# Rows 26 and 27 take their neighbours by DMA, SyncE issues part of the shifting DMAs, and the last row is done in halves

## What was changed

- Unit 8 (rows 26 and 27) joins the units that take their neighbours by shifting DMAs; its `laplace` product is gone, and `add_near(8)` stands behind `add_x(10)`, which makes y of row 29.
- For units 6, 7 and 8 the third shifting DMA goes from GpSimd's queue to SyncE's, among the stores.
- Row 31's hidden product goes into two PSUM banks by halves, its relu is two activations, and its output product starts on the first half.
- Some loads of x are issued earlier, VectorE's order from unit 8 on is changed, `mix_matrices` goes one unit later, and TensorE reads its expert numbers in steps 4 to 9.

```diff
-LAP_AT = {2: 2, 1: 1}
+LAP_AT = {1: 1}
+X_AT = {2: (1,), 3: (2,), 4: (3,), 5: (4, 5), 6: (6,), 7: (7,)}
+SHIFTED_BY_TWO = (6, 7, 8)
-SHIFTED = [u for u in range(NU) if UNITS[u].start < 26]
+SHIFTED = [u for u in range(NU) if SIZE[u] > 1]
...
+            def shift_down(u):
+                sp.wait_ge(y_done, u + 1)
+                sp.wait_ge(far_done, u - 1)
+                sp.dma_start(near[1:P - 1, u % 2, 1, 0:SIZE[u]], y[2:P, u % YB, 0:SIZE[u]]).then_inc(near_down[u % 2], 16)
...
-                    load_x(b // GROUP - 1)
+                    for g in X_AT[b // GROUP]:
+                        load_x(g)
...
-            load_x(NG - 1)
-            for u in range((B - 20) // GROUP + 1, NU - 1):
+            shift_down(6)
+            store(4)
+            shift_down(7)
+            store(5)
+            shift_down(8)
+            for u in range(6, NU - 1):
                 store(u)
...
-                nc.gpsimd.dma_start(both[1:P - 1, 1], rows[2:P]).then_inc(near_in[k], 16)
+                if u not in SHIFTED_BY_TWO:
+                    nc.gpsimd.dma_start(both[1:P - 1, 1], rows[2:P]).then_inc(near_in[k], 16)
...
-                if t < B:
+                if t < B - 1:
...
+                if t == B - 1:
+                    halves = hT[:, t % NH].rearrange("p (n c) s -> p n (c s)", n=2)
+                    act.wait_ge(h_left_ready, 1)
+                    act.wait_ge(o_done, t - NH + 1)
+                    nc.scalar.activation(halves[:, 0], h_bank[1][:, LEFT], ACT.Relu).then_inc(relu_left_done, 1)
+                    act.wait_ge(h_ready, B)
+                    nc.scalar.activation(halves[:, 1], h_bank[0][:, RIGHT], ACT.Relu).then_inc(relu_done, 1)
...
-                if u == 1:
+                if u == 2:
                     mix_matrices()
...
             add_x(9)
+            points(8)
             neighbours(9)
-            points(8)
+            local_terms(8)
             points(9)
-            local_terms(8)
+            add_near(7)
+            add_x(10)
+            finish(7)
             local_terms(9)
-            add_x(10)
-            add_near(7)
-            finish(7)
+            neighbours(10)
+            points(10)
+            add_near(8)
             finish(8)
             finish(9)
-            neighbours(10)
-            points(10)
             add_x(11)
...
             def out_row(b, acc, e):
-                pe.wait_ge(relu_done, b + 1)
+                if b < B - 1:
+                    pe.wait_ge(relu_done, b + 1)
+                else:
+                    pe.wait_ge(relu_left_done, 1)
                 for c in range(C):
+                    if b == B - 1 and c == C // 2:
+                        pe.wait_ge(relu_done, B)
...
-                if t % 4 == 0 and LEAD <= t < B - 4:
-                    experts.update(numbers(nc, itok_sb, mybir.EngineType.PE, t + 4, t + 8))
+                if LEAD <= t < LEAD + 6:
+                    experts.update(numbers(nc, itok_sb, mybir.EngineType.PE, 4 * t - 8, 4 * t - 4))
```

More of the change, by code:

```diff
@@ L142, in build @@
         relu_done = sem("relu_done")
+        h_left_ready = sem("h_left_ready")
+        relu_left_done = sem("relu_left_done")
         o_done = sem("o_done")
@@ L145, in build @@
         near_in = [sem(f"near_in{i}") for i in range(2)]
+        near_down = [sem(f"near_down{i}") for i in range(2)]
         far_done = sem("far_done")
@@ L449, in add_near @@
             def add_near(u):
-                dve.wait_ge(near_in[u % 2], 48 * (u // 2 + 1))
+                dve.wait_ge(near_in[u % 2], 16 * sum(2 if v in SHIFTED_BY_TWO else 3 for v in range(u % 2, u + 1, 2)))
+                if u in SHIFTED_BY_TWO:
+                    dve.wait_ge(near_down[u % 2], 16 * (SHIFTED_BY_TWO.index(u) // 2 + 1))
                 n = SIZE[u]
@@ L632, in hidden_row @@
                 for c in range(C):
+                    into = h_bank[b % 2]
                     if b == 0 and c == C // 2:
                         pe.wait_ge(slot_dve, slots_by(b, False))
-                    last = nc.tensor.matmul(h_bank[b % 2][:, c * S:(c + 1) * S], w1_slot[:, b % NS, c * P:(c + 1) * P],
+                    if b == B - 1 and c == C // 2:
+                        last.then_inc(h_left_ready, 1)
+                        pe.wait_ge(relu_done, b)
+                    if b == B - 1 and c >= C // 2:
+                        into = h_bank[0]
+                    last = nc.tensor.matmul(into[:, c * S:(c + 1) * S], w1_slot[:, b % NS, c * P:(c + 1) * P],
                                             xT[:, b], start=True, stop=True)
```

## The computation

```python
# x: [32, 128, 128] (row b, s, d); expert e = itok[b]; ALPHA = 2
h = relu(x @ wi.T + 2*(x @ cwa.T) @ cwb.T + 2*(x @ ewa[e].T) @ ewb[e].T)      # 128 -> 512
y = x + h @ wo.T + 2*(h @ coa.T) @ cob.T + 2*(h @ eoa[e].T) @ eob[e].T        # 512 -> 128
lap_x = y[.., d-1] - 2*y + y[.., d+1]      # reflected at the ends
lap_y = y[.., s-1, :] - 2*y + y[.., s+1, :]
out = y + zX[b]*lap_x + zY[b]*lap_y + zR[b]*y*(1 - y)
```

## The kernel as it stood

| | us |
|---|---|
| median of 3 runs (lowest, highest) | 75.17 (74.84, 75.93) |
| profiled execution: time, span | 76.0, 73.9 |
| PE, PEld busy | 69.1, 66.1 |
| DVE busy | 50.3 |
| ACT busy | 36.3 |
| POOL busy | 21.4 |

### Profiler output for the unedited kernel

One profiled execution on the slowest core, in us unless ns is written; L12 is line 12 of the kernel. 1 busy time (PEld: TensorE's weight loads), 2 busy tenths in 40 slices (PEclk: granted clock), 3 DMA queues, 4 the chain that ended last, 5 costly groups with the idle time before them and its releaser, 6 DMA issues. The chain is left out here.

```text
span 73.9 us, 1920 instructions
## 1 busy us (share of the span) xinstructions
PE 69.1 (93%) x630; PEld 66.1 (89%) x630; DVE 50.3 (68%) x146; ACT 36.3 (49%) x73; POOL 21.4 (29%) x43
## 2 busy tenths in 40 slices
PE   5999799999999999999999999999999999996950
PEld 5943699999999999999999999999989999995850
DVE  0039999900430888979783976497979994599980
ACT  0825386633094359336733863395755465455200
POOL 4009688600080044006200710080713562000000
PEclk9999999999999999999999999999999999999999
DMA  1999759799999999999999999999998676020512
GB/s 9 316 356 398 222 190 369 229 303 403 335 344 334 264 288 364 264 350 324 304 309 357 316 296 289 367 277 285 278 333 248 221 218 175 11 71 0 163 49 75
DMA packets 10889, 19.05 MB, mean 258 GB/s; under 512 B 1722, under 2 KB 3002, under 8 KB 10880
## 3 DMA queue, kind: packets, MB, share of 16 engines
q1 hardware_dynamic: 8928, 14.93, 59.5%
q0 software_dynamic: 1376, 3.41, 17.3%
q10 hardware_dynamic: 576, 0.59, 2.3%
HBM read 6.08 MB, written 2.10 MB: 111 GB/s over the span
## 5 line engine op out<-in xcount | busy, mean ns | idle before, releaser
L642 PE MATMUL bank<-w,hT 128*128 x256 | 33.4, 275 | 0.7 <-ACT hT L350 0.7
L635 PE MATMUL bank<-xT,w_slot 128*128 128x128 f32 x256 | 33.6, 276 | 0.0
L642 PEld LDWEIGHTS bank<-w,hT 128*128 128x128 f32 x256 | 30.9, 192 | 0.9 <-issue 0.9
L635 PEld LDWEIGHTS bank<-xT,w_slot 128*128 128x128 f32 x256 | 31.0, 192 | 0.5 <-issue 0.2
L350 ACT ACTIVATE hT<-bank 128x512 f32<-128x512 f32 x32 | 19.0, 594 | 20.6 <-PE bank L635 20.1
L289 POOL DMA_DIRECT2D near<-y x8 | 4.8, 594 | 33.4 <-DVE y L436 29.1
L337 ACT ACTIVATE q<-y,lin_far,neg_zr 128x128 f32<-128x128 f32 x26 | 11.6, 484 | 2.8 <-DVE y L436 2.8
L436 DVE TENSOR_TENSOR y<-bank,x_sb 128x512 f32<-128x512 f32 (+2 forms) x13 | 6.3, 482 | 8.6 <-PE bank L642 8.6
L467 DVE SCALAR_TENSOR_TENSOR local<-side,z_sb,point 128x128 f32<-128x128 f32 x31 | 9.1, 347 | 0.7
L458 DVE TENSOR_TENSOR point<-q,y 128x512 f32<-128x512 f32 (+2 forms) x12 | 5.9, 499 | 4.4 <-ACT q L337 4.3
L484 DVE SCALAR_TENSOR_TENSOR res<-far,z_sb,local 128x128 f32<-128x128 f32 x26 | 7.5, 347 | 0.2
(11 more groups left out here) (43 smaller groups left out, 32.8 us busy)
## 6 DMA issues: line engine op xcount, KB each, us to landing
w_slot<-w SPq DMA_DIRECT2D x28, 256.0 KB, 4.5
near<-y POOLq DMA_DIRECT2D x10, 252.0 KB, 5.1
xT<-in_xt SPq DMA_DIRECT2D x8, 256.0 KB, 4.3
x_sb<-in_xs SPq DMA_DIRECT2D x8, 256.0 KB, 4.5
out<-res SPq DMA_DIRECT2D x5, 256.0 KB, 4.6
near<-y POOLq DMA_DIRECT2D x6, 126.0 KB, 3.6
bw_sb<-in_bw SPq DMA_DIRECT2D x2, 256.0 KB, 3.3
a_sb<-in_a SPq DMA_DIRECT2D x2, 256.0 KB, 4.3
```

The costliest lines, as they stand in the source:

```text
L635: last = nc.tensor.matmul(h_bank[b % 2][:, c * S:(c + 1) * S], w1_slot[:, b % NS, c * P:(c + 1) * P], xT[:, b], start=True, stop=True)
L642: last = nc.tensor.matmul(acc, hT[:, b % NH, c], w2[:, bass.ds(e, 1), c * D:(c + 1) * D].rearrange("p a d -> p (a d)"), start=(c == 0), st ...
```

## Timing with the edit

Run time went up by 0.6%.

| | before | changed |
|---|---|---|
| median of 20 runs (lowest, highest), us | 75.31 (74.81, 75.98) | 75.75 (75.09, 77.28) |
| ratio, 95% interval | | 1.006 [1.0038, 1.0082] |
| profiled execution: time, span, us | 76.0, 73.9 | 75.61, 73.4 |
| PE, DVE busy, us | 69.1, 50.3 | 68.6, 50.4 |

The forecast was 74.2 us. The two profiled executions are not alike: the one before took 0.69 us more than its median, the changed one 0.14 us less. (Ratios leave out executions over 1.5% above a kernel's fastest; the profile from which the prediction was read is of such an execution, and so are those of four experiments, named by their times, from which only single stretches are read.)

A forecast was written before the change was run, and what follows sets the result against it. VectorE was taken to bound the kernel's end: 1.4 us of waiting goes, a 0.43 us sum is added, and the last sum ends 0.95 us earlier, at 70.92 instead of 71.87; forecast 74.2 us, range 73.4 to 75.2.

The forecast's parts named there:

- the wait for rows 22 and 23: VectorE idle 1.37 us until these rows' neighbours landed; moving the third copy to SyncE's queue takes out 1.4 us.
- the 0.95 us: VectorE's last sum ends at 70.92 instead of 71.87, its remaining 8.27 us plus 0.43 us starting from 62.22.
- The x loads lie where TensorE waits for nothing.: The move of the x loads falls where TensorE has no wait; no cost was given for it.
- the halves bring nothing of their own: At the end, row 31's last product ends near 68.45, before VectorE wants it near 69.2, so no gain.
- The way to slower that the prediction feared: GpSimd's second copy for rows 26 and 27 lands at 69.7, wanted about 67.2: 76.7 us; slower by over 2%: 0.07.
- That sum: The added VectorE sum of neighbours for rows 26 and 27, 0.43 us by the like sum; two final sums stay.

## Looking back

### Why the prediction was wrong

**What sets the outcome.** The change takes out a wait that the kernel does not have in an execution near its median. The prediction rested on one profiled execution, in which VectorE waited 1.37 us for the shifted neighbours of rows 22 and 23. That execution took 76.0 us where the median was 75.17. In a second profile of the unchanged kernel, of an execution of 75.36 us, the third copy landed in 4.5 us instead of 5.8 and the sum followed y of rows 26 and 27 without any wait. Nor did it wait in the profile of the kernel before with the halves of row 31 alone, or with the early loads of x alone. From that y to the end of the last sum the kernel before takes 8.99 us there, the changed kernel 9.03 us. So nothing was gained, and what the change lengthens elsewhere is left: 1.006 times the time before, interval 1.0038 to 1.0082.

**The step that failed.** The prediction priced the wait for rows 22 and 23 at 1.4 us, and took the 0.95 us that it worked out inside the profiled execution off the median. The wait was 1.37 us there and nothing in the second profile. The table of times before the change has the profiled execution 0.83 us above the median, nearly as much as the forecast gain. Within its own execution the sum was good: from y of rows 26 and 27 to the end of the last sum it forecast 61.80 to 70.92, which is 9.12 us, and 9.03 were measured. Part of that is luck, as it counted no gap in VectorE's work, and the changed kernel has one of 0.20 us ahead of its last two sums.

**"The x loads lie where TensorE waits for nothing."** Wrong in the changed kernel's profile. One load of x of 256 KB moved ahead on SyncE's queue; the third copy of rows 16 to 19, on GpSimd's queue, then landed in 6.7 us instead of 5.9, its sum waited 1.16 us instead of 0.39, y of rows 24 and 25 and with it a relu came late, and from y of rows 16 to 19 to y of rows 26 and 27 it took 14.80 us, where the kernel before has 14.55 and 14.29 in its two profiles. With the loads put back there was no wait and this stretch was 14.29. Over all ten profiles, that sum waited 0.54 to 2.53 us in the five kernels with the early loads, and 0.39 us once and not at all four times without them. The Trainium skill, "DMA: Bandwidth & Descriptors", section "Issuing engines are not separate DMA queues", says that transfers from all issuing engines run on the same 16 DMA engines and interleave; the trace agrees, with 1.82 instead of 1.59 MB on SyncE's queue in the 8 us in which GpSimd's copy took 0.8 us longer. In the time this cost is not separated: with the loads put back the ratio to before was 1.0048 [1.001, 1.0086], against 1.006, and the kernel before with the early loads alone came to 0.9994 [0.9934, 1.0055].

**The end, a term that was missing.** The prediction put the way from the last sum to the end of the span at no change. From the last sum to the end of the span the kernel before takes 2.03 and 2.07 us in two profiles, the changed kernel 2.23, and its variants with the x loads put back and without the sum for rows 26 and 27 take 2.30 and 2.46. With the loads put back, it takes 11.41 us from y of rows 26 and 27 to the end of the span, where the kernel before has 11.06: 0.35 us, or 0.47%, near the measured 0.48% (interval 0.10% to 0.86%). Moving two of the copies to SyncE, alone, in the kernel before made it 1.07% slower (interval 0.59% to 1.54%, six runs), with 0.51 us more after the last sum and 0.22 us more ahead of it in its profile, 0.20 of them a gap right ahead of that sum. In all of these a code load of 8 KB starts 0.34 to 0.38 us after the last sum, ahead of the last store's packets, and that store takes 1.8 to 2.2 us to land. In the kernel before, also with the halves or the early loads added, the load starts 1.18 to 1.20 us after the last sum, with the last packets, and the store takes 1.6 us. That the two go together is shown, not that the load is the cause.

The copies are not the only way to the longer end. Taking SyncE's copies out of the changed kernel did not mend it: 2.92 us after the last sum, with the load 0.78 us after that sum, ratio 1.0075 [1.0025, 1.0126]. Which instruction stream the load belongs to is not shown. If one stream decides it, the edits leave two: only VectorE's and GpSimd's instructions differ from the kernel before in all six kernels with the early load (the changed one, its four variants, and the kernel before with SyncE's copies). TensorE's and ScalarE's are unchanged where SyncE's copies alone were added; SyncE's, in the changed kernel without these copies, is that of the kernel before with the early loads alone, which has the short end (2.04 us). The Trainium skill, "Runtime: NRT & Kernel Launch", section "Instruction fetch mechanics", says that each engine refills its instruction memory in blocks by a DMA queue of its own while it runs. The trace agrees as far as it has such a queue with single packets of 8 KB; by that rule a stream that is longer or shorter by a few instructions moves the load, which no run here tested by itself.

**What held.** The prediction had VectorE want row 31's product near 69.2, after TensorE is done with it, so that the halves bring nothing of their own. In the profiles this holds: y of row 31 starts at 69.16, the product ends at 68.47, and from y of rows 26 and 27 to the end of the last sum the changed kernel needs 9.04 us without the halves and 9.03 with them. In the time it does not: without the halves the ratio to before was 1.0148 [1.0082, 1.0214] in six runs, and why is open. In the kernel before, where VectorE waits 0.23 us for TensorE at the end, the halves alone shorten that stretch by 0.30 us, and the time by nothing that was measured (0.9996 [0.996, 1.0033]). The way to slower that the prediction feared, copies of rows 26 and 27 that land too late, did not come: GpSimd's two took 2.1 and 2.5 us, and their sum waits for nothing. That sum was counted with 0.43 us; leaving it out shortened the stretch by 0.09 us only. TensorE, which then makes the product of these rows again, ended row 31's product at 68.97 us instead of 68.47, and y of row 31 followed it at 69.00.

### What to carry to other kernels

Compare the time of the profiled execution with the median before a wait is priced from it: where the profile is longer by about the gain that one hopes for, a second profile of the unchanged kernel answers first whether the wait is there at all. When the DMA engines are full, as here, a transfer moved ahead on one queue can delay copies on another, so look at who waits for the copies in flight beside it. Here stretches from one fixed instruction to another compared executions better than spans did.

### What the runs showed that was not expected

- The start differs between executions: y of rows 16 to 19 begins between 47.25 and 48.30 us in the profiles of executions of 74.89 to 76.17 us, and in the same kernel, the one before, at 47.25 and 47.95. Spans carry that difference, the stretches do not.
- A wait can have slack behind it: 0.54 us of waiting for the copies of rows 16 to 19 cost nothing downstream (14.30 us from y of these rows to y of rows 26 and 27, against 14.29 with no wait). With 1.16 us that way took 14.80, 0.51 more; but it also took 14.55 with a wait of 0.39 and 14.59 with none, so up to 0.30 of such a difference need not be the wait's.
- VectorE stands idle for 0.20 us ahead of one of its last two sums in the changed kernel, in it with the x loads put back, without the halves and without the sum for rows 26 and 27, and in the kernel before with SyncE's copies alone; in the kernels without SyncE's copies that gap is not there. The profile puts it down to TensorE's last product, but that cannot be the reason in all of them: in the changed kernel the sum behind the gap is row 30's, which by the program does not wait for that product, and without the sum for rows 26 and 27 the product ends at 70.47 and the sum starts at 70.75, where in the kernel before with the halves the same end of 70.47 lets it start at 70.50. What VectorE waits for, and why it goes with the copies, is open.
